# Six expert weight loads issued together, counted in order by GpSimd, and a written-out TensorE loop

## What was changed

ScalarE issues the loads of experts 2 to 7 one behind the other, ahead of its work on tile 1, each counted on a semaphore of its own. GpSimd waits for these in order and raises `experts_loaded`. TensorE's loop over tiles 1 to 36 is replaced by instructions written out for tiles 1 to 38, in the form that tiles 37 and 38 had. ScalarE's laps are all in its loop.

```diff
@@ gpsimd
             pool.memset(th[:], 0.0).then_inc(filled, 1)
+            for e in range(2, EXPERTS):
+                pool.wait_ge(loads[e], 48)
+                pool.sem_inc(experts_loaded, 16)
@@ tensor
             pe.wait_ge(d_acc, done(d_acc, TILES - 1))
-            with pe.Fori(0, (SLOTS // XR - 1) // 4) as lap:
-                last_expert = expert_of(lap * (4 * XR))
-                expert = loaded_expert(lap * (4 * XR) + 1)
-                for s in range(4 * XR):
-                    i = lap * (4 * XR) + (s + 1)
-                    tile_up(i, expert)
-                    tile_transpose(i + 1, (s + 2) % XR, lap * 4 + (s + 2) // XR)
-                    if s < 4 * XR - 1:
-                        next_expert = loaded_expert(i + 1)
-                    tile_down(i - 1, last_expert)
-                    tile_hidden(i)
-                    last_expert, expert = expert, next_expert
-            last_expert = expert_of(SLOTS - XR)
-            for i in range(SLOTS - XR + 1, SLOTS):
+            last_expert = expert_of(0)
+            for i in range(1, SLOTS):
                 expert = loaded_expert(i)
                 tile_up(i, expert)
                 if i + 1 < SLOTS:
@@ scalar
             def load_expert(e):
-                act.wait_ge(experts_loaded, 16 * e)
                 act.dma_start(experts[:, EXPERTS - 1 - e, :].rearrange("p (k u) -> p k u", k=KC),
-                              split_w[e].rearrange("k p u -> p k u")).then_inc(experts_loaded, 16)
+                              split_w[e].rearrange("k p u -> p k u")).then_inc(loads[e], 16)
...
-            load_expert(2)
+            for e in range(2, EXPERTS):
+                load_expert(e)
             tile_x_hi(1)
             tile_part_hi(0)
             tile_h_hi(0)
...
-            for e in range(3, EXPERTS):
-                load_expert(e)
-                lap_tiles(e - 3)
-            with act.Fori(EXPERTS - 3, SLOTS // XR - 1) as lap:
+            with act.Fori(0, SLOTS // XR - 1) as lap:
                 lap_tiles(lap)
```

## The computation

```python
scores = softmax(x @ gate_w.T); topk_w, topk_idx = top_k(scores, 2)   # x: 2048 x 512
cw = zeros(T, 8).at[arange(T)[:, None], topk_idx].add(topk_w / topk_w.sum(-1))
def body(acc, (w1e, w2e, cwe)):          # w1e: 512 x 704, w2e: 352 x 512
    g, u = split(x @ w1e, 2)
    return acc + cwe[:, None] * (silu(g) * u @ w2e)
moe = scan(body, 0, (w1, w2, cw.T))
out = x + moe + shared(x)
```

## The kernel as it stood

| what | value |
|---|---|
| median of 3 runs | 1083.7 us (1081.5 to 1086.74) |
| span of the profiled execution | 1077.2 us |
| PE busy | 907.7 us (84%) |
| DVE / ACT / POOL busy | 565.0 / 328.9 / 189.3 us |
| 766 to 850 us: PE busy of 84 us, DMA share | 80.25 us, 0.55 |
| 850 to 934 us: PE busy of 84 us, DMA share | 81.75 us, 0.24 |
| 934 to 1018 us: PE busy of 84 us, DMA share | 80.05 us, 0.21 |
| packets of the six ScalarE loads (queue q10) | 3168, 13.37 MB |

### One profiled run, no edit

One profiled execution on the slowest core, in us unless ns is written; L12 is line 12 of the kernel. 1 busy time (PEld: TensorE's weight loads), 2 busy tenths in 40 slices (PEclk: granted clock), 3 DMA queues, 4 the chain that ended last, 5 costly groups with the idle time before them and its releaser, 6 DMA issues.

```text
span 1077.2 us, 16501 instructions
## 1 busy us (share of the span) xinstructions
PE 907.7 (84%) x5073; PEld 503.6 (47%) x5074; DVE 565.0 (52%) x994; ACT 328.9 (31%) x563; POOL 189.3 (18%) x198
## 2 busy tenths in 40 slices
PE   1887868998999898899799979998899999999700
PEld 1655423444444344556355554444555566566400
DVE  3599598386776655412488866223333333333244
ACT  0332312244445344242033342111333333333200
POOL 1122143100000000000355510740000000000075
PEclk9999998999999999899899978999999999999955
DMA  8512031364555541900201036530564422222177
GB/s 295 125 53 64 7 110 31 128 201 146 190 199 184 190 158 40 389 11 0 82 30 49 39 106 257 195 147 12 207 238 172 154 78 86 70 78 85 52 227 241
DMA packets 79432, 138.01 MB, mean 128 GB/s; under 512 B 9176, under 2 KB 33752, under 8 KB 79392
## 3 DMA queue, kind: packets, MB, share of 16 engines
q1 hardware_dynamic: 71104, 107.33, 29.6%
q0 software_dynamic: 5120, 16.78, 4.7%
q10 hardware_dynamic: 3168, 13.37, 3.5%
HBM read 82.41 MB, written 55.05 MB: 128 GB/s over the span
## 4 chain that ended last, share of the span: by engine, by line
PE 35%; DMA 5%; issue 4%; DVE 4%; ACT 1%; POOL 1%; DVEq 0%; ACTq 0%; POOLq 0%
PE bank L955 7%; PE bank L937 6%; PE bank L938 6%; PE bank L887 6%; PE bank L596 3%; PE bank L898 3%; DMA xn<-sorted_y,slot_u 3%; DMA experts<-split_w 2%; PE bank L788 2%; PE bank L804 1%; POOL xn L584 1%; DVE stats L1516 1%; DVE xn L1530 1%; PE bank L869 1%; ACT w_relu L1113 0%
## 5 line engine op out<-in xcount | busy, mean ns | idle before, releaser
L676 PE MATMUL bank<-xT_hi,wq 128*128 (+1 forms) x384 | 146.4, 381 | 6.8 <-DVE xT_lo L1390 4.0
L676 PE MATMUL bank<-xT_lo,wq 128*128 (+1 forms) x384 | 146.2, 381 | 0.0
L937 PE MATMUL bank<-experts,xgT_hi 128*128 x312 | 97.1, 318 | 10.9 <-issue 9.1
L938 PE MATMUL bank<-experts,xgT_hi 128*128 x312 | 96.8, 317 | 0.0
L1702 DVE SCALAR_TENSOR_TENSOR th<-bank,tg 128x352 f32<-128x352 f32 x39 | 20.5, 525 | 133.7 <-ACT tg L1186 133.7
L697 PE MATMUL bank<-wq,fT_hi 128*128 128x512 f16 x192 | 74.6, 389 | 18.8 <-DVE fT_lo L1403 13.6
L584 POOL DMA_INDIRECT xn<-sorted_y,slot_u x32 | 33.5, 1048 | 322.3 <-DMA sorted_y<-ty 309.0
L697 PE MATMUL bank<-wq,fT_lo 128*128 128x512 f16 x192 | 74.4, 388 | 0.0
L955 PE MATMUL bank<-experts,thT_hi 128*128 x234 | 69.6, 379 | 2.9 <-DMA experts<-split_w 1.4
L676 PEld LDWEIGHTS bank<-xT_hi,wq 128*128 128x128 f16 x384 | 37.8, 98 | 53.3 <-DVE xT_lo L1390 3.9
L1398 DVE SCALAR_TENSOR_TENSOR fused<-bank,uscale,silu 128x512 f32<-128x512 f32 x48 | 35.9, 747 | 48.6 <-issue 27.2
(11 more groups left out here) (234 smaller groups left out, 1868.2 us busy)
## 6 DMA issues: line engine op xcount, KB each, us to landing
split_w<-unit_split SPq DMA_DIRECT2D x32, 544.0 KB, 3.1
experts<-split_w ACTq DMA_DIRECT2D x6, 2176.0 KB, 9.4
unit_f<-in_L_ffn_w SPq DMA_DIRECT2D x32, 352.0 KB, 3.7
sorted_x<-zeros SPq DMA_DIRECT2D x3, 3328.0 KB, 22.5
xg<-sorted_x SPq DMA_DIRECT2D x39, 256.0 KB, 2.7
sorted_y<-ty SPq DMA_DIRECT2D x39, 256.0 KB, 2.0
experts<-split_w SPq DMA_DIRECT2D x2, 2176.0 KB, 19.8
x_res<-in_x SPq DMA_DIRECT2D x8, 512.0 KB, 10.5
```

Source lines behind the costliest of these rows:

```text
L676: last = pe.matmul(bank[at][:], wq[:, c, (t * KC + k) * P:(t * KC + k + 1) * P], part[:, k, bass.ds(g * GW, GW)], start=(k == 0 and part i ...
L937: pe.matmul(bank[1][:, 0:HID], part[:, k, :], experts[:, EXPERTS - 1 - expert, at:at + HID], start=first, stop=end)
L938: last = pe.matmul(bank[2][:, 0:HID], part[:, k, :], experts[:, EXPERTS - 1 - expert, at + HID:at + 2 * HID], start=first, stop=end)
```

## Expected

TensorE was taken to bound the kernel from 757 to 1018 us. 1083.7 + 20.8 (late fetch) + 15 (six loads) = about 1119 us; it predicted 1118 us, range 1101 to 1127.

## On the chip

New time over old: 1.0328, so slower.

The changed kernel takes 1118.99 us (median of 4 runs, 1118.39 to 1120.7) against 1084.62 us before: a ratio of 1.0328, 95% interval 1.03 to 1.0355, 34.4 us slower. The profiled execution has a span of 1116.8 us.

The account below looks back on a forecast made before the run.

Parts of the forecast that it names:

- The main cause: TensorE ahead of each tile_up: fetching the expert's number there makes 31.3 us of gaps replace 9.1 us; without expert waits, +20.8 us.
- The two halves inside: TensorE ahead of tile_up: late fetches add 31.3 us of gaps; 9.1 us of old gaps and 1.4 us of waits go.
- the gap of 0.80 us that was counted: TensorE's "issue" gap before the last tile's first matmul, taken for 37 tiles, plus 1.67 us once.
- The loop's gaps: TensorE's "issue" gaps ahead of tile_up at loop entry, two jumps back, exit and last tile: 9.1 us; entry and jump gaps go.
- The second cause: ScalarE issues six loads in a row ahead of tile_x_hi(1), which TensorE awaits: 15 us, or 2 us if the queue takes all.
- GpSimd's counting is off the path: GpSimd's counting of the loads was claimed to be off the path; no time was added for it.
- The way to the other side: TensorE's sequencer hides every fetch and the queue takes all loads: 10.5 us go, 2 us come, 1075 us; faster by over 0.5%: 0.05.

## Review

### Why the prediction was right

The forecast was 1118 us, in a range of 1101 to 1127 us; the time is 1119.0 us. Both causes that it named are shown by kernels with one of them taken out. Its terms are each off by some 1 to 2 us, and that the errors partly cancel, so that the sum comes within 1 us, is luck.

**The main cause: TensorE reads the next tile's expert number, and waits on its load, right ahead of the matmuls that need it.** The forecast set 31.3 us of gaps against the 9.1 us of the loop, less 1.4 us of waits for weights, +20.8 us. With the old loads put back, so that the written-out loop and the late read alone differ from the kernel before, the time was 1105.1 us, +20.6 us. The two halves inside both came out a little larger than forecast, by about as much as the runs can tell apart. With the read moved back between the transposes and tile_down the kernel took 1086.3 us instead of 1119.0, 32.7 us less than with it late, where the forecast had 31.3: the tile's period shrinks by about 0.9 us, from 7.40 to 6.51 us, a little more than the gap of 0.80 us that was counted. And with only the loop written out, the number read early and the old loads, it took 1071.6 against 1084.5 us, 12.8 us less (10.4 to 16.8 by the interval), where the forecast had 10.5. The gap is no matter of code length: the same late read inside the old loop took 1114.5 us, 30.0 us more than before.

**Why it was hidden before.** The gap was forecast from the last tile, the one that had the new form already; why the other place hides it was left open. The trace shows it. At each tile's end TensorE's weight loads wait up to 0.4 us for the high and low parts of the hidden rows. In the changed kernel the read of the number, 0.30 us long, starts 0.01 us behind the end of that wait; with the steps behind it, 1.27 us pass until tile_up's first weight load, and only six transposes, 0.45 us, cover them. At the early place the read starts about 4.0 us ahead of that wait's end, while tile_up's matmuls run, and 0.44 us pass. With the number read early and only the wait on the load's count left late, it is 0.62 us and the time was 1095.1 us: of the 32.7 us, the read makes 23.9 and the wait with its count 8.8.

**The loop's gaps.** The forecast took the gaps at the loop's entry, jumps and exit (2.06, 2.30, 2.25 and 1.67 us) for the loop's own, though it saw two reads at the exit, and let them go with it. With the loop written out and the number read early one gap of 1.6 us, at tile 1, is left. But most of what these gaps held was the main cause again and not the jump: at the start of each lap and behind the loop the old code read two numbers right ahead of tile_up. In the trace of the kernel before, the jump back takes 0.22 us and ends before its gap of 2.30 us begins; the two reads stand inside the gap. Whether a loop that also reads early across its laps would do as well was not tried. No stall shows behind the first jump back itself: it starts at 839.0 us, takes 0.22 us, and the loop's next instruction starts at 839.3 us.

**The second cause: six loads in a row hold ScalarE.** Forecast as 15 us on the path. That term was the author's estimate, and no run shows what it was worked out from. What the trace of the kernel before shows is two shorter rows of issues, both on SyncE's queue: of three zero fills in a row, 104 packets per DMA engine each (3328 KB in packets of 2 KB, over 16 engines), the first was issued in 0.7 us and the others in 5.5 and 6.7 us, and two expert loads behind a load of 4096 KB took 2.8 and 3.5 us. What the runs showed in the term's place: ScalarE is held for 15.1 us, TensorE waits 16.6 us for it instead of 2.0 us, and with the old loads put back the kernel takes 13.9 us less. The fit is closer than its footing. On ScalarE's queue three loads, 99 packets per DMA engine, went through in 0.4 to 0.6 us each; the fourth, 132 with it, held it for 3.1 us, the others for 5.1 and 5.2 us. With three loads together the kernel took 1072.6 us, 13.7 us less than with six, otherwise equal but for the later loads, which went out one by one. That GpSimd's counting is off the path was not tried alone; with three loads together TensorE's waits for it are 1.1 us, against 1.2 us for the loads themselves where GpSimd does not count.

**The way to the other side** (every read of a number hidden and all six loads issued without a hold, 1075 us) needed two things, and neither came about. Where the read was moved back and the loads were put back, so that both costs were gone by other means, the time was 1071.6 us: its size was about right.

### What to carry to other kernels

Read a register that an engine's next work needs while that engine still has work queued, not behind the point where it waits for another engine: a read and its wait that opened no gap in one place cost 0.9 us per tile in another, and the tail of the loop showed most of the price in advance. Look at what a loop does at the start of a lap before blaming its jump: here it was the same read. Several large transfers issued in a row from an engine that also computes can hold it: here six held everything behind them for 15.1 us, the three beyond the third for 13.5 us of it, and it paid to issue three, do the work that others wait for, and issue the rest later. When one change bundles several, take the parts apart: here the written-out loop with the number read early was worth 12.8 us, hidden under 33 and 14 us of loss.

### What the runs showed of the hardware

- In the changed kernel three loads of 33 packets per DMA engine each (99) were issued on ScalarE's queue in 0.4 to 0.6 us each; the fourth, 132 with it, held ScalarE for 3.1 us, the fifth and sixth for 5.1 and 5.2 us. Whether packets or bytes decide was not taken apart. A load of 2.2 MB in each 5.1 to 5.2 us would be about 430 GB/s, an estimate from these two issues; from 757 to 772 us the DMA moved 409 GB/s in the mean. From issue to landing the six loads took 7.9 to 27.7 us.
- Reading a number on TensorE's instruction queue took 0.30 us by its record, and late, with what follows from it, it cost 23.9 us over 37 tiles, 0.65 us each.
- The wait against the register's value and its count, right ahead of tile_up with the number read early, cost 8.8 us over 37 tiles, 0.2 us each.
- The two jumps back in TensorE's loop took 0.21 and 0.22 us by their records; at the loop's end, where the jump isn't taken, 0.08 us.
- A tile written out took 6.48 to 6.52 us in the three kernels that read the number and wait early, in the loop of before 6.55 us, with the same matmuls. That constant indices are the reason was not tried alone.
